# Turning the quantized rows through 32x32 squares on VectorE and plain DMAs, with a new order of the first loads and the last down products

### Which function is being tuned?

```python
scale = cond @ norm_w.T + 1.0
ms = jnp.mean(x * x, axis=-1, keepdims=True)
h = x * (scale[:, None, :] * jax.lax.rsqrt(ms + EPS))
u = h @ up_w.T
val, gate = jnp.split(u, 2, axis=-1)
h = val * jax.nn.gelu(gate, approximate=False)
hq = act_quant(h)        # per row: round(h * 127/max|h|), then scaled back
wq = weight_quant(down_w)  # -1, 0 or 1 times mean|down_w|
return hq @ wq.T + x
```

### Which lines change?

The integers of a tile are now made by ScalarE, which writes column f of the first half and column f of the second half side by side, so that two bf16 integers share a 32-bit word. VectorE turns these words in squares of 32x32. One DMA stores the turned squares to DRAM and four DMAs read them back, each into pieces of 64 integers (128 bytes) of `h_q`; the down product then reads its weights from `h_q` with a step of two integers. This is done for all tiles but the last two, which TensorE turns. In the first body, the squares of the second two tiles are summed between the up blocks, the up weights come in blocks of 512 KB after the first, the first chunk is issued by ScalarE, and there are two warm-up matmuls in the place of the second four. In the second body the down products of the first come one tile later, two of them in its last tile; in the last tile the turn of the tile before takes the place of a down product, and that down product comes after.

```diff
-WARM_UP = 4, 4
+WARM_UP = 4, 1
...
-            def turn(t, j, reused):
-
-                if reused:
-                    wait_alone(sp, y_ready, t - TILES + 1, sp_passed)
-                wait_alone(sp, h_int_ready, t + 1, sp_passed)
-                sp.dma_start_transpose(h_q[:, j, :, :], h_int[:, j % 2, :]).then_inc(turned[j], 16)
+            def store_blocks(i, j, reused):
+                t = i * TILES + j
+
+                wait_alone(sp, h_blocks_ready, t + 1, sp_passed)
+                if reused:
+                    wait_alone(sp, turned[j], 16 * QUADS * i, sp_passed)
+                sp.dma_start(block_rows[j], h_blocks[:, j % 2, :]).then_inc(blocks_stored, 16)
+
+            def gather_blocks(t, j, reused):
+
+                if reused:
+                    wait_alone(sp, y_ready, t - TILES + 1, sp_passed)
+                wait_alone(sp, blocks_stored, 16 * (t + 1), sp_passed)
+                for q in range(QUADS):
+                    sp.dma_start(h_q[:, j, :].rearrange("p (g q x) -> p q g x", g=QUADS, q=QUADS)[:, q, :, :],
+                                 block_rows[j, q * SQUARE:(q + 1) * SQUARE].rearrange("a (r g x) -> (a r) g x",
+                                                                                      r=QUADS, g=QUADS))\
+                        .then_inc(turned[j], 16)
...
-            for n in range(UP_BLOCKS):
-                for k in range(K):
-                    if n == 0:
-                        sp.dma_start(xt_sb[:, 0, k, 0:TOK], x_cols[0, :, k, 0:TOK]).then_inc(xt_first_loaded[k], 16)
-                    sp.dma_start(up_sb[:, n, k, :], up_t[:, n, k, :]).then_inc(up_loaded[n][k], 16)
-                if n == 0:
-                    sp.dma_start(x_sb[:, 0, :, :], x_rows[0]).then_inc(x_first_loaded, 16)
+            for k in range(K):
+                sp.dma_start(xt_sb[:, 0, k, 0:TOK], x_cols[0, :, k, 0:TOK]).then_inc(xt_first_loaded[k], 16)
+            sp.dma_start(up_sb[:, 0, 1, :], up_t[:, 0, 1, :]).then_inc(up_first_loaded[1], 16)
+            sp.dma_start(x_sb[:, 0, :, :], x_rows[0]).then_inc(x_first_loaded, 16)
+            sp.dma_start(up_sb[:, 1, :, :], up_t[:, 1, :, :]).then_inc(up_loaded[0], 16)
+            sp.dma_start(up_sb[:, 2, :, :], up_t[:, 2, :, :]).then_inc(up_loaded[1], 16)
+            sp.dma_start(x_sb[:, 1, :, :], x_rows[1]).then_inc(x_loaded, 16)
+            sp.dma_start(up_sb[:, 3, :, :], up_t[:, 3, :, :]).then_inc(up_loaded[2], 16)
...
-            nc.gpsimd.memset(warm[:, :], 0.0).then_inc(warm_ready, 1)
...
+                rows = h_q[:, j, :].rearrange("p (g t e) -> p e g t", g=QUADS, e=HALVES)
                 for n in range(FCH):
-                    mm = nc.tensor.matmul(y_of(i, j)[:, 0:D], h_q[:, j, n, :], down_q[:, n, :],
+                    mm = nc.tensor.matmul(y_of(i, j)[:, 0:D], rows[:, n // QUADS, n % QUADS, :], down_q[:, n, :],
                                           start=(n == 0), stop=(n == FCH - 1))
...
-                    if second and j == 0:
-                        pe.wait_ge(down_q_ready, 1)
-                    if not first:
-                        down_product(i - 1, j, not (second and j < 2))
+                    if last and j == TILES - 1:
+                        near_transposes()
+                    elif second and j >= 1:
+                        if j == 1:
+                            pe.wait_ge(down_q_ready, 1)
+                        for n in range(j - 1, j if j < TILES - 1 else TILES):
+                            down_product(i - 1, n, n >= 2)
+                    elif not first and not second:
+                        down_product(i - 1, j, True)
...
-            warm_up(WARM_UP[1])
-            pe.wait_ge(scale_ready, 1)
+                warm_up(WARM_UP[1])
...
+            def integers(t, slot, reused):
+
+                act.wait_ge(round_ready, t + 1)
+                if reused:
+                    act.wait_ge(h_blocks_ready, t - 1)
+                nc.scalar.activation(h_int[:, slot, :].rearrange("p (f e) -> p e f", e=HALVES),
+                                     h_round[:, slot, :].rearrange("p (e f) -> p e f", e=HALVES), ACT.Copy, bias=-ROUND)\
+                    .then_inc(h_int_ready, 1)
...
-                    if first and j == 0:
-
-                        act.wait_ge(x_loaded, 16)
-                        for n in range(TILES // 2, TILES):
-                            sum_of_squares(i, n)
...
+                if n == 2:
+
+                    act.wait_ge(x_loaded, 16)
+                    for j in range(TILES // 2, TILES):
                         sum_of_squares(0, j)
...
+            act.wait_ge(ident_zero, 1)
+            act.dma_start(up_sb[:, 0, 0, :], up_t[:, 0, 0, :]).then_inc(up_first_loaded[0], 16)
...
-            def integers(i, j, reused):
+            def turn_blocks(i, j, reused):
                 t, slot = i * TILES + j, j % 2
 
-                dve.wait_ge(round_ready, t + 1)
+                dve.wait_ge(h_int_ready, t + 1)
                 if reused:
-                    dve.wait_ge(turned[(j - 2) % TILES], 16 * (i + j // 2))
-                nc.vector.tensor_scalar(h_int[:, slot, :], h_round[:, slot, :], -ROUND, None, ALU.add)\
-                    .then_inc(h_int_ready, 1)
+                    dve.wait_ge(blocks_stored, 16 * (t - 1))
+                nc.vector.transpose(h_blocks[:, slot, :].bitcast(I32).rearrange("p (r g c) -> p g r c", r=QUADS, g=QUADS),
+                                    h_int[:, slot, :].bitcast(I32).rearrange("p (g a r) -> p g r a", r=QUADS, g=QUADS))\
+                    .then_inc(h_blocks_ready, 1)
```

More of the change, by code:

```diff
@@ L96, in gated_ffn @@
         rs = sb("rs", [P, TILES], F32)
-        rs_quant = sb("rs_quant", [P, TILES], F32)
         rs_next = sb("rs_next", [P, TILES], F32)
@@ L120, in gated_ffn @@
         spare_ps = psum("spare_ps", [P, BLOCK], F32)
+        scale_ps = [spare_ps, y_ps[1]]
         first_ps = [[gate_ps[0], val_ps[0], gate_ps[1], val_ps[1]], [setup_ps, spare_ps, y_ps[0], y_ps[1]]]
         cond_loaded = sem("cond_loaded")
-        up_loaded = [[sem(f"up_loaded{n}{k}") for k in range(K)] for n in range(UP_BLOCKS)]
+        up_first_loaded = [sem(f"up_first_loaded{k}") for k in range(K)]
+        up_loaded = [sem(f"up_loaded{n}") for n in range(1, UP_BLOCKS)]
         down_loaded = sem("down_loaded")
@@ L171, in gated_ffn @@
         h_int_ready = sem("h_int_ready")
+        h_blocks_ready = sem("h_blocks_ready")
+        blocks_stored = sem("blocks_stored")
+        near_turned = sem("near_turned")
+        near_h_q_ready = sem("near_h_q_ready")
         turned = [sem(f"turned{n}") for n in range(TILES)]
@@ L224, in store_row @@
                              x_sb[:, bass.ds(b, 1), :, :].rearrange("p o j d -> p (o j d)")).then_inc(stored, 16)
-            def turn(t, j, reused):
+            def store_blocks(i, j, reused):
[5 more added lines that the diff above has]
+            def gather_blocks(t, j, reused):
                 if reused:
                     wait_alone(sp, y_ready, t - TILES + 1, sp_passed)
-                wait_alone(sp, h_int_ready, t + 1, sp_passed)
-                sp.dma_start_transpose(h_q[:, j, :, :], h_int[:, j % 2, :]).then_inc(turned[j], 16)
+                wait_alone(sp, blocks_stored, 16 * (t + 1), sp_passed)
[4 more added lines that the diff above has]
+                        .then_inc(turned[j], 16)
             def body(i, first, load, last):
                 for j in range(TILES):
-                    if not (last and j == TILES - 1):
-                        turn(i * TILES + j, j, not first)
+                    by_tensor = last and j >= TILES - 2
+                    if not by_tensor:
+                        store_blocks(i, j, not first)
                     if j % per_batch == 1 and not first:
@@ L269, in _, with rsqrt @@
         def _(pool):
-            def rsqrt(chain, tiles):
+            def rsqrt(chain, tiles, first):
                 v, y, w = ms[:, tiles], rs_next[:, tiles], newton[:, tiles]
@@ L287, in rsqrt @@
                     pool_wait(newton_step, at + 4)
-                    nc.gpsimd.tensor_tensor(y, w, y, ALU.mult).then_inc(newton_step, 1)
-                pool_wait(newton_step, (chain + 1) * steps)
+                    if first and n == RSQRT_STEPS - 1:
+                        nc.gpsimd.tensor_tensor(rs[:, tiles], w, y, ALU.mult).then_inc(rs_ready, 1)
+                        pool.sem_inc(newton_step, 1)
+                    else:
+                        nc.gpsimd.tensor_tensor(y, w, y, ALU.mult).then_inc(newton_step, 1)
             def use_rs(tiles):
-                nc.gpsimd.tensor_scalar(rs_quant[:, tiles], rs_next[:, tiles], QMAX, None, ALU.mult)\
-                    .then_inc(rs_ready, 1)
                 nc.gpsimd.tensor_copy(rs[:, tiles], rs_next[:, tiles]).then_inc(rs_ready, 1)
@@ L308, in _ @@
             early, late = slice(0, TILES // 2), slice(TILES // 2, TILES)
[L309 to L314, removed]
+            pool_wait(sumsq_ready, TILES // 2)
```

(135 more changed lines are left out.)

52 lines of the change are left out of this document (30 added, 22 removed).

### What did one profiled run look like?

The page is one execution under the profiler, slowest core; times in us unless marked ns, Lnnn a source line. Parts: engine busy times, 40 slices in busy tenths (PEclk is TensorE's granted clock), DMA queues, the critical chain, the costliest instruction groups (busy, mean ns, idle before and its releaser), DMA issues.

```text
span 219.7 us, 4110 instructions
## 1 busy us (share of the span) xinstructions
PE 211.8 (96%) x1052; PEld 168.0 (76%) x1052; DVE 171.9 (78%) x400; ACT 106.8 (49%) x175; POOL 36.6 (17%) x168
## 2 busy tenths in 40 slices
PE   7999697999999999999999999999999999999994
PEld 3688575888888878888877888887788888878873
DVE  1586898999697886969789687978869796986684
ACT  3547687456344464337443453445643374443322
POOL 2163334001400033000510023000320005000000
PEclk9999999999999999999999999999999999999999
DMA  4984254223803274321723247122833222232332
GB/s 127 341 320 179 52 151 137 49 48 81 257 16 79 51 211 123 95 48 28 259 48 95 48 100 234 33 65 46 235 99 95 48 43 63 40 95 51 95 95 95
DMA packets 40329, 24.04 MB, mean 109 GB/s; under 512 B 33472, under 2 KB 34304, under 8 KB 40192
## 3 DMA queue, kind: packets, MB, share of 16 engines
q1 hardware_dynamic: 40320, 23.93, 40.4%
HBM read 11.60 MB, written 4.19 MB: 72 GB/s over the span
## 4 chain that ended last, share of the span: by engine, by line
PE 80%; DVE 4%; POOL 4%; issue 4%; ACT 3%; DMA 2%; SPq 1%; POOLq 0%; ACTq 0%; DVEq 0%
PE val_ps L370 34%; PE gate_ps L370 34%; PE y_ps L395 11%; DMA up_sb<-up_t 2%; ACT down_q L521 1%; POOL newton L286 1%; POOL newton L284 1%; POOL newton L282 1%; ACT square L466 1%; POOL rs_next L288 1%; DVE h L595 1%; ACT gelu L477 1%; ACT h_round L485 1%; DVE down_round L677 1%; SPq L248 0%
## 5 line engine op out<-in xcount | busy, mean ns | idle before, releaser
L477 ACT ACTIVATE gelu<-gate_ps,rs 128x512 f32<-128x512 f32 x62 | 42.6, 687 | 93.7 <-PE gate_ps L370 88.5
L595 DVE TENSOR_TENSOR h<-val_ps,gelu 128x512 f32<-128x512 f32 x61 | 42.2, 691 | 26.5 <-PE val_ps L370 22.7
L370 PE MATMUL val_ps<-up_hi,xs_hi 128*128 128x512 f32 (+1 forms) x120 | 49.1, 409 | 0.0
L370 PE MATMUL gate_ps<-up_hi,xs_hi 128*128 128x512 f32 x120 | 47.2, 394 | 1.9 <-ACT gelu L477 1.7
L370 PE MATMUL gate_ps<-up_hi,xs_lo 128*128 128x512 f32 x120 | 46.8, 390 | 0.0
L370 PE MATMUL val_ps<-up_hi,xs_lo 128*128 128x512 f32 (+1 forms) x120 | 46.8, 390 | 0.0
L370 PE MATMUL gate_ps<-up_lo,xs_hi 128*128 128x512 f32 x120 | 46.7, 389 | 0.0
L370 PE MATMUL val_ps<-up_lo,xs_hi 128*128 128x512 f32 (+1 forms) x120 | 46.5, 387 | 0.0
L485 ACT ACTIVATE h_round<-h,round_bias,quant 128x1024 f32<-128x1024 f32 x31 | 38.6, 1244 | 2.9 <-DVE quant L641 1.7
L395 PE MATMUL y_ps<-down_q,h_q 128*128 128x256 bf16 x240 | 31.3, 274 | 1.2 <-ACT down_q L521 1.2
L395 PEld LDWEIGHTS y_ps<-down_q,h_q 128*128 128x128 bf16 x240 | 21.1, 98 | 10.8 <-issue 7.1
(11 more groups left out here) (102 smaller groups left out, 175.1 us busy)
## 6 DMA issues: line engine op xcount, KB each, us to landing
y_rows<-x_sb SPq DMA_DIRECT2D x15, 256.0 KB, 2.2
x_sb<-x_rows SPq DMA_DIRECT2D x7, 512.0 KB, 3.8
xt_sb<-x_cols SPq DMA_DIRECT2D x7, 512.0 KB, 4.5
up_sb<-up_t SPq DMA_DIRECT2D x8, 256.0 KB, 6.0
down_sb<-down_t SPq DMA_DIRECT2D x1, 1024.0 KB, 8.7
x_sb<-x_rows SPq DMA_DIRECT2D x2, 256.0 KB, 6.2
h_q<-h_int SPq DMA_TRANSPOSE x31, 3.1
xt_sb<-x_cols SPq DMA_DIRECT2D x2, 128.0 KB, 2.9
```

The source lines that it names most:

```text
L370: mm = nc.tensor.matmul(out[:, 0:columns.stop - columns.start], x_part, up_part[:, n, k, columns], start=(m == 0), stop=(m == len(every) - 1))
L477: nc.scalar.activation(gelu[:, c, :], gate[:, :], ACT.Gelu, scale=rs[:, j:j + 1]).then_inc(gelu_ready, 1)
L595: nc.vector.tensor_tensor(h[:, slot, columns], val[:, :], gelu[:, c, :], ALU.mult)\
```

### How long did it take before?

| | before |
|---|---|
| time, median of 3 runs (lowest to highest) | 220.8 us (220.18 to 221.06) |
| the profiled execution's own time | 221.53 us |
| its span in the profile | 219.7 us |
| TensorE matmuls, busy | 211.8 us (96%) |
| VectorE, busy | 171.9 us (78%) |
| ScalarE, busy | 106.8 us (49%) |
| GpSimd, busy | 36.6 us (17%) |
| DMA packets / of them under 512 bytes | 40,329 / 33,472 |
| DMA, share of 16 engines' span | 40.4% |
| chain that ended last: TensorE's share | 80% |

### What was expected?

TensorE was taken to bound the kernel, so gains came from the ends: minus 1.6, 1.2 and 0.8 us, with 0.4 us given back, about minus 3.2 us in sum. Forecast 217.6 us, range 215.2 to 222.5.

### What happened to the run time?

New time over old: 1.005, so close to no change.

The changed kernel takes 221.8 us (median of six runs, 221.27 to 222.48) against 220.84 us (six runs, 220.18 to 221.12) for the kernel before. The ratio is 1.005, with a 95% interval of 1.0028 to 1.0073: the change makes the kernel about 1.0 us slower.

What follows compares the result with a forecast made beforehand.

Steps and rivals of the forecast that it cites:

- I give 0.4 us back: ScalarE, nearly full between 20 and 40 us, also makes the integers, an estimated 1.2 us a tile: 0.4 us lost.
- similar size: In the middle, the integers leave VectorE and a turn of about the same duration enters.
- the 1.7 us behind the second reciprocal root: At the start, TensorE's wait for a gelu should go, as late squares are summed earlier: minus 1.6 us.
- the 1.2 us for the down weights: At the start, TensorE's wait for these weights should go, as they are wanted a tile later: minus 1.2 us.
- The earlier second up chunk and the shorter warm-up: At the start, ScalarE awaits that chunk for 2.42 us; issuing it earlier and warming up less: minus 0.8 us.
- My way to a slower kernel: DMA gather: at 40 ns a piece, queues need about 7.5 us a tile; about 245 us. Any slowdown over 0.5%: chance 0.21.
- nothing changes between 40 and 210 us: In the middle, matmuls fill the 6.37 us between down products, no wait ends on another engine, and nothing shortens them.
- a weight load at a step of two integers or of one: In the down products, reading weights at a 4-byte step is no slower than a plain load's 98 ns.

### Why was the prediction wrong?

**The main cause.** The new turn was put into a loop over the queues of ScalarE and VectorE for which TensorE waits until 43 us. Round, integers, turn, second product, maximum, row factors, and the next rounding wait for each other: 5.74 us a tile, where TensorE needs 5.44 us for a tile without a down product, and 6.4 to 6.5 us where the work on the down weights and the scaled inputs stands on the same queues. With the turn of before alone put back, three times round took 15.17 us in the place of 18.67, and the kernel 217.83 us in the place of 221.8. With the new turn kept and only moved behind the second gelu and the row factors in the first two bodies, three times round took 15.91 us and the kernel 218.3 us. By the ratios to the kernel before (1.005, 0.987 and 0.987) both are 1.8%, 4.0 us, below the change. So the cost came from the place of the turn in the queues. For its work and its traffic a rest of some 0.8 us is left, which the profiles show at the third body (60.63 against 59.83 us) and the times cannot tell from nothing.

**What failed.** The prediction forecast 3.2 us less; the step that failed was that ScalarE "now also makes the integers, an estimated 1.2 us a tile by its rounding instruction; I give 0.4 us back". The instruction was nearly right (1.36 us), the price was not: 4.0 us. I counted busy time against room on one engine, and the turn on VectorE at nothing. But the integers stood in front of the second gelu on ScalarE's queue, and the turn in front of the second product on VectorE's, so each lengthened the way from one row factor to the next by its whole duration, where only the 0.69 us of VectorE's integers had stood before. That could have been summed before: rounding 1.24, integers 1.24 by the estimate, turn 0.69, product 0.69, maximum 0.69 and some 0.6 for the row factors are 5.2 us, too close to 5.44 to call it hidden, before the work on the down weights. Then the turn came out at 1.10 us, not at "similar size" to 0.69.

**What held.** The two stalls that the change was to remove are gone: the 1.7 us behind the second reciprocal root and the 1.2 us for the down weights do not stand in the profile after. With the turn of before put back, the rest of the change is worth 2.8 us (217.83 against 220.67), as much as the 1.6 and the 1.2 us that were forecast for the two; no run takes them apart. They were gained and then spent again on the loop.

**What was mis-sized.** The earlier second up chunk and the shorter warm-up were to bring 0.8 us. In the profiles TensorE was no sooner through the start for them: it reached the third tile at 18.69 us before and at 18.94 us in the kernel with the new loads and the turn of before, though the first gelu came at 16.14 us, after 17.61. No run puts the old loads alone back, so what they are worth is not shown. In the profile of the change TensorE waited 1.6 us for the second up block, now one load of 512 KB; with these loads cut in two the wait went and the time stayed (221.84 us), since the first gelu, which opens the loop, waits for the first rows of `x` and their reciprocal root until 17.08 us, and not for TensorE. Nor did the cut bring anything with the turn of before (218.14 against 217.83 us).

**The other side.** My way to a slower kernel was the DMA: at 40 ns for each piece of 128 bytes the down products would wait for the turned tiles, and the time would be about 245 us. It did not happen: a store and a gather together take 38 engine-microseconds, at most 19 ns for each of the 2,048 pieces, and TensorE never waited for a turned tile. The kernel became slower by another way than the one I named, so it is luck that 221.8 us lies within the stated range of 215.2 to 222.5 us. The Trainium skill, in "DMA: Bandwidth & Descriptors", Rules for kernel authors, advises against transposing by a plain DMA with a rearranged access pattern and gives a factor of 19. This trace shows a milder case: the squares are turned on VectorE first, the DMA moves runs of 128 bytes, and it costs 38 against 24 engine-microseconds.

**The middle.** That nothing changes between 40 and 210 us was right from 43 us on, where TensorE's last wait for the loop ends: 6.36 against 6.37 us between down products, and 98 ns for a weight load at a step of two integers or of one.

### What carries over to other kernels?

Before an instruction is moved to an engine with room, find the loop that it joins: go round from one result to the same result of the next tile, over the queues in order, and compare the sum with the time that the bounding engine needs for a tile in that very stage. Here the steady stage (6.37 us a tile) hid a loop of 5.74 us and the first tiles (5.44 us), with the work of the setup on the same queues, did not. Work that nobody needs soon belongs behind the work on that loop in each queue; moving it there was worth 1.8% with no work added or taken away. And a wait that stands in the list need not be on the chain: the 1.6 us wait for the up block was cut away and the time stayed.

### What did the hardware show?

The turn of 128x512 words on VectorE took 1.10 us, against 0.69 us for a maximum over as many elements. The Trainium skill, in "Vector Engine (DVE) Microarchitecture Reference", 3.8 on the reshape front-end, says that the transpose keeps up one element per cycle in each lane; no row here shows that cycle, but this turn took 1.6 times as long as the maximum. No run tells whether the 32-bit words or the strided reading, at a step of four words, makes the difference.

In both kernels the first matmuls of the products start 0.43 us apart, until about 9.0 us before and 9.5 us after, and later ones 0.23 us apart, while the granted clock reads 1.00, the 2.4 GHz level, throughout. No run was made on this.
